# Expert numbers read in fours behind TensorE's products, and a context that arrives already transposed

### What is the reference?

```python
kv_c = kv @ W_kvc                      # 64 latent columns
q_c = q @ W_dq                         # 96 columns; q is layernorm(x)
scores = (q_nope . k_nope + rope(q_rope) . rope(k_rope)) * scale     # 16 heads
attn = softmax(where(k_ids <= seg_id and k_ids >= seg_id - 8, scores, -1e30))
x = x + (attn @ v).reshape(...) @ W_o
h = layernorm(x)
top_w, top_idx = top_k(softmax(h @ W_router), 8)      # of 64 experts; top_w normalized
g, u = h @ W_gate[e], h @ W_up[e]                     # 256 -> 96
x = x + sum over the 8 experts of top_w * (silu(g) * u) @ W_down[e]
```

### What does the change do?

In the expert stage the table has four entries ahead of the first tile in place of two, and a pass's expert numbers are read in fours: those of tiles 0 to 3 ahead of the pass's first transpose, those of the four tiles before the pass and of tiles 4 to 7, 8 to 11 and 12 to 15 each after a slot's gate and up products. A pass reads 20 numbers where it read 18. In the attention stage the context is stored in DRAM with its 256 columns as 2 x 128 on the partitions; it is loaded straight to `ctxT`, its two transposes are gone, ScalarE copies two blocks of `m4` in place of four, and the products go to blocks 2 and 3 of `m4`. The load of the next batch's context now waits for the products of this batch's.

```diff
--- before.py
+++ after.py
@@ -34,6 +34,7 @@
 NCH = 4
 XB = 8
 UNROLL = 16
+QUAD = 4
 NT = -(-((NTOK * TOPK - NE) // P + NE) // UNROLL) * UNROLL
 NCASTS = 5
 STATS = [(0, 1), (1, 4), (4, 8), (8, 12), (12, NB)]
@@ -91,8 +92,8 @@
         wdq = carve(DK * QC).rearrange("p (k c) -> p k c", k=DK)
         wk = carve(DK * P).rearrange("p (k c) -> p k c", k=DK)
         xn = carve(D)
-        ctxb = carve(D)
-        xcT = carve(4 * P).rearrange("p (k c) -> p k c", k=4)
+        ctxT = carve(DK * P).rearrange("p (k c) -> p k c", k=DK)
+        xcT = carve(DK * P).rearrange("p (k c) -> p k c", k=DK)
         qcT = carve(P)[0:QC, :]
         ktok = carve(P)
         kT = carve(P)
@@ -181,7 +182,7 @@
         cmpc = picked[:, 2:4, :]
         cum = sb("cum", [P, 3, NE])
         tmap = sb("tmap", [P, 10, 2])
-        tabi = sb("tabi", [1, 2, NT + 4], I32)
+        tabi = sb("tabi", [1, 2, NT + QUAD], I32)
 
         xt = sb("xt", [P, XB, ROW])
         outrow = [srow.rearrange("p (k r) -> p k r", k=TOPK), xt[:, :, :]]
@@ -337,7 +338,7 @@
             sp.dma_start(cst[:, :], consts).then_inc(S["ld_const"], 16)
             sp.dma_start(segi[:, :], seg).then_inc(S["ld_seg"], 16)
             sp.dma_start(xall[:, 0, :], x[0]).then_inc(S["ld_x0"], 16)
-            sp.dma_start(ctxb, ctx[0]).then_inc(S["ld_ctx"], 16)
+            sp.dma_start(ctxT, ctx[0]).then_inc(S["ld_ctx"], 16)
             for dst, src in ((wukT, w_uk_t), (wuqT, w_uq_t), (wkvcT, w_kvc_t), (wkr, w_kr)):
                 sp.dma_start(dst, src).then_inc(S["ld_w1"], 16)
             for dst, src in ((wdq, w_dq), (wk[:, :, 0:LAT], w_kvc), (wq[:, :, LAT:P], w_qr), (wrt[:, :, :], w_router)):
@@ -349,9 +350,9 @@
             def step(b, g):
                 first = isinstance(b, int) and b == -1 and g == 2
 
-                if g == 1 and live(b, 1):
-                    need(sp, S["inT_mm"], at(b, 1))
-                    sp.dma_start(ctxb, ctx[bass.ds(at(b, 1), 1), :, :].rearrange("b t d -> (b t) d")).then_inc(S["ld_ctx"], 16)
+                if g == 0 and live(b, 1) and live(b, 0):
+                    sp.wait_ge(S["qk_mm"], after(b, 0))
+                    sp.dma_start(ctxT, ctx[bass.ds(at(b, 1), 1)].rearrange("b p k t -> p (b k) t")).then_inc(S["ld_ctx"], 16)
                 if first:
                     soon = STATS[1][1]
                     sp.dma_start(xall[:, 1:soon, :], x[1:soon].rearrange("b t d -> t b d")).then_inc(S["ld_x1"], 16)
@@ -524,7 +525,7 @@
         def _(act):
 
             act.wait_ge(S["inT_mm"], 1)
-            nc.scalar.activation(xcT, m4, ACT.Copy).then_inc(S["inT_ev"], 1)
+            nc.scalar.activation(xcT, m4[:, 0:DK, :], ACT.Copy).then_inc(S["inT_ev"], 1)
 
             for h in range(NG):
                 act.wait_ge(S["fold_mm"], h + 1)
@@ -566,8 +567,8 @@
 
                 if g == 3 and live(b, 1):
                     act.wait_ge(S["qk_mm"], after(b, 1))
-                    nc.scalar.activation(qcT, m4[0:QC, 0, :], ACT.Copy).then_inc(S["qc_ev"], 1)
-                    nc.scalar.activation(ktok[:, 0:LAT], m4[:, 1, 0:LAT], ACT.Copy).then_inc(S["k_ev"], 1)
+                    nc.scalar.activation(qcT, m4[0:QC, 2, :], ACT.Copy).then_inc(S["qc_ev"], 1)
+                    nc.scalar.activation(ktok[:, 0:LAT], m4[:, 3, 0:LAT], ACT.Copy).then_inc(S["k_ev"], 1)
 
                 if cur := group(b, g, 1):
                     d, gg = cur
@@ -771,7 +772,7 @@
                 if g == 3 and live(b, 1):
                     dve.wait_ge(S["qk_mm"], after(b, 1))
                     dve.wait_ge(S["k_ev"], after(b, 1))
-                    k0 = m4[:, 1, LAT:P]
+                    k0 = m4[:, 3, LAT:P]
                     V.tensor_tensor(ktok[:, LAT:P], k0, const("cos"), ALU.mult)
                     V.tensor_tensor(kropet[:, 0:HALF], k0[:, HALF:ROT], const("sin")[:, 0:HALF], ALU.mult)
                     V.tensor_tensor(kropet[:, HALF:ROT], k0[:, 0:HALF], const("sin")[:, HALF:ROT], ALU.mult).then_inc(S["krope_b"], 1)
@@ -835,8 +836,8 @@
                 V.tensor_scalar(skip[:, c, :], (pM, pQ)[c][:, 2 * P:3 * P], const("tok"), float(SKIP), ALU.is_gt, ALU.mult)
             dve.wait_ge(S["tab_ev"], 2)
             tabr = tabf[0:1, :, :, :].rearrange("p m a c -> p m (a c)")
-            V.memset(tabi[0:1, 0, 0:2], 0)
-            V.tensor_copy(tabi[0:1, 0, 2:NT + 2], tabr[:, 0, 0:NT])
+            V.memset(tabi[0:1, 0, 0:QUAD], 0)
+            V.tensor_copy(tabi[0:1, 0, QUAD:NT + QUAD], tabr[:, 0, 0:NT])
             V.tensor_copy(tabi[0:1, 1, 0:NT], tabr[:, 1, 0:NT]).then_inc(S["tab_all"], 1)
             skipr = skip[:, :, :].rearrange("p c a -> p (c a)")
 
@@ -889,12 +890,9 @@
             def transpose_inputs(b):
 
                 pe.wait_ge(S["xn_set"], after(b, 1))
-                pe.wait_ge(S["ld_ctx"], after(b, 1) * 16)
                 need(pe, S["kT_ev"], at(b, 1))
                 for k in range(DK):
-                    T.transpose(m4[:, k, :], xn[:, k * P:k * P + P], ident)
-                for k in range(DK):
-                    last = T.transpose(m4[:, 2 + k, :], ctxb[:, k * P:k * P + P], ident)
+                    last = T.transpose(m4[:, k, :], xn[:, k * P:k * P + P], ident)
                 last.then_inc(S["inT_mm"], 1)
 
             pe.wait_ge(S["ld_const"], 16)
@@ -981,10 +979,11 @@
 
                 if g == 3 and live(b, 1):
                     pe.wait_ge(S["inT_ev"], after(b, 1))
+                    pe.wait_ge(S["ld_ctx"], after(b, 1) * 16)
                     for k in range(DK):
-                        T.matmul(m4[0:QC, 0, :], wdq[:, k, :], xcT[:, k, :], start=(k == 0), stop=(k == DK - 1))
+                        T.matmul(m4[0:QC, 2, :], wdq[:, k, :], xcT[:, k, :], start=(k == 0), stop=(k == DK - 1))
                     for k in range(DK):
-                        last = T.matmul(m4[:, 1, :], xcT[:, 2 + k, :], wk[:, k, :], start=(k == 0), stop=(k == DK - 1))
+                        last = T.matmul(m4[:, 3, :], ctxT[:, k, :], wk[:, k, :], start=(k == 0), stop=(k == DK - 1))
                     last.then_inc(S["qk_mm"], 1)
 
                 if cur := group(b, g, 3):
@@ -1031,9 +1030,12 @@
 
             held = {}
 
+            def fetch(n, q):
+                held[q] = entries(pe, 0, n * UNROLL + (q + 1) * QUAD, QUAD, NE - 1)
+
             def slot(n, j):
                 if j == 0:
-                    held["expert"] = entries(pe, 0, n * UNROLL, UNROLL + 2, NE - 1)
+                    fetch(n, 0)
 
                 if (t := tile_at(n, j, -1)) is not None:
                     p = t % NCH
@@ -1044,13 +1046,18 @@
 
                 if (t := tile_at(n, j, 0)) is not None:
                     p = t % NCH
-                    e = held["expert"][t + 2]
+                    e = held[t // QUAD][t % QUAD]
                     pe.wait_ge(S["xtT_ev"][p], tile_done(n, t))
                     for k in range(DK):
                         last = T.matmul((pE, pS)[p % 2][:, 0:2 * FF], xtT[:, p % 2, k, :],
                                         wgu[:, bass.ds(e, 1), k, :].rearrange("p e f -> p (e f)"), start=(k == 0), stop=(k == DK - 1))
                     last.then_inc(S["gu_mm"][p], 1)
 
+                if j == 0 and not early_tile(n, -1):
+                    fetch(n, -1)
+                if j % QUAD == QUAD - 1 and j < UNROLL - 1:
+                    fetch(n, j // QUAD + 1)
+
                 if (t := tile_at(n, j, 1)) is not None:
                     p = t % NCH
                     pe.wait_ge(S["hid_set"][p], tile_done(n, t))
@@ -1109,7 +1116,7 @@
     pre, ffn = "L0_xattn_W_", "L0_ffn_W_"
     arrays = {
         "x": w("x"),
-        "ctx": w("ctx_2048"),
+        "ctx": w("ctx_2048").reshape(NB, P, DK, P).transpose(0, 3, 2, 1),
         "seg": w("itok_BxS_0_1023").T,
         "consts": table(),
         "w_kvc": w(pre + "kvc").reshape(DK, P, LAT).transpose(1, 0, 2),
```

### What did one profiled run look like?

One profiled execution on the slowest core, in us unless ns is written; L12 is line 12 of the kernel. 1 busy time (PEld: TensorE's weight loads), 2 busy tenths in 40 slices (PEclk: granted clock), 3 DMA queues, 4 the chain that ended last, 5 costly groups with the idle time before them and its releaser, 6 DMA issues. The chain is left out here.

```text
span 802.0 us, 14857 instructions
## 1 busy us (share of the span) xinstructions
PE 672.4 (84%) x3995; PEld 524.3 (65%) x3996; DVE 474.3 (59%) x1602; ACT 389.1 (49%) x1451; POOL 410.7 (51%) x435
## 2 busy tenths in 40 slices
PE   4899989889888889888832499999999999999575
PEld 4466666666656656666521388888889788888364
DVE  0664876777767778778756155444445454455175
ACT  1464656565655665665610255555555555555000
POOL 1221356655545655555657166666666566666300
PEclk9998999999999999999975699999999999999799
DMA  8999322222222212222328556555555555542498
GB/s 280 233 205 191 100 86 92 66 92 83 81 79 98 89 62 90 81 79 85 123 67 247 144 156 170 148 149 157 153 166 157 138 158 160 151 105 67 186 423 334
DMA packets 67382, 114.91 MB, mean 143 GB/s; under 512 B 13699, under 2 KB 53083, under 8 KB 64992
## 3 DMA queue, kind: packets, MB, share of 16 engines
q1 hardware_dynamic: 52000, 80.90, 37.2%
q0 software_dynamic: 15360, 33.74, 11.4%
HBM read 70.20 MB, written 52.76 MB: 153 GB/s over the span
## 5 line engine op out<-in xcount | busy, mean ns | idle before, releaser
L513 POOL DMA_INDIRECT parts<-scratch,idt x192 | 187.8, 978 | 117.6 <-issue 77.6
L460 POOL DMA_INDIRECT rows<-wdn,slots x120 | 118.0, 984 | 42.0 <-issue 33.0
L847 DVE TENSOR_SCALAR idt<-xt,skip 128x1 int32<-128x1 f32 x192 | 41.0, 214 | 155.2 <-ACT act_ L604 155.2
L481 POOL TENSOR_TENSOR wdn<-wdn 128x256 f32<-128x256 f32 x64 | 46.9, 732 | 143.8 <-DVE wdn L700 143.2
L576 ACT ACTIVATE wdn<-pS,wdn 128x128 f32<-128x128 f32 x256 | 90.1, 373 | 0.0
L1050 PE MATMUL pE<-wgu,xtT 128*128 x384 | 79.6, 330 | 0.0
L1050 PE MATMUL pS<-wgu,xtT 128*128 x384 | 78.9, 328 | 0.0
L944 PEld LDWEIGHTS pS<-wdn 128*128 128x128 f32 x512 | 69.0, 196 | 15.2 <-issue 11.3
L929 PE MATMUL pQ<-wdn 96*128 96x512 f32 x128 | 74.6, 666 | 0.4 <-ACT wdn L569 0.4
L944 PE MATMUL pS<-wdn 128*128 128x128 f32 x512 | 68.9, 279 | 0.0
L998 PE MATMUL pY<-wdn 128*128 128x256 f32 x256 | 67.6, 387 | 0.3 <-ACT wdn L547 0.3
(11 more groups left out here) (192 smaller groups left out, 1432.8 us busy)
## 6 DMA issues: line engine op xcount, KB each, us to landing
xt<-rows SPq DMA_DIRECT2D x192, 129.0 KB, 2.3
wgu<-in_w_gu SPq DMA_DIRECT2D x16, 768.0 KB, 4.1
wgu<-parts SPq DMA_DIRECT2D x12, 1024.0 KB, 15.7
rows<-xt SPq DMA_DIRECT2D x8, 1032.0 KB, 13.5
wdn<-parts SPq DMA_DIRECT2D x4, 1024.0 KB, 28.8
parts<-scratch,idt POOLq DMA_INDIRECT x192
wdn<-in_ctx SPq DMA_DIRECT2D x16, 128.0 KB, 2.0
wgu<-in_w_o SPq DMA_DIRECT2D x1, 2048.0 KB, 9.4
```

What stands on the lines that cost most here:

```text
L460: nc.gpsimd.indirect_dma_start(rows.ap(), bass.IndirectOffsetOnAxis(ap=slots[:, a, k:k + 1], axis=0), outrow[a][:, k, :], None).then_inc(S ...
L481: nc.gpsimd.tensor_tensor(qs[:, gg % 2, :, LAT:P], ropet[:, 0], ropet[:, 1], ALU.add).then_inc(S["rope_set"][gg], 1)
L513: nc.gpsimd.indirect_dma_start(parts.ap(), bass.IndirectOffsetOnAxis(ap=idt[:, t % XB:t % XB + 1], axis=0), yt[:, p, :], None, bounds_chec ...
L847: V.tensor_scalar(idt[:, t % XB:t % XB + 1], xt[:, t % XB, IDC:IDC + 1], skipr[:, bass.ds(n * UNROLL + t, 1)], None, ALU.add)
```

### What were the times without the change?

| | before |
|---|---|
| median of 3 runs | 802.94 us (800.22 to 803.75) |
| profiled execution, its own time | 804.01 us |
| its span | 802.0 us |
| TensorE busy in the span | 672.4 us (84%) |
| TensorE busy, 100 to 200 us (attention) | 88.14 us of 100 |
| TensorE busy, 470 to 750 us (experts) | 260.53 us of 280, granted clock 1.00 |
| VectorE, ScalarE, GpSimd busy, 470 to 750 us | 140.81, 143.63, 180.32 us |
| DMA engines' mean busy share, 470 to 750 us | 0.50 |

### What was predicted before the run?

TensorE was taken to set the expert stage's pace, with one hole per pass. The sum was 802.9 - 9.2 (expert reads) - 2.3 (attention transposes) = 791.4 us; the forecast was 791.5 us, range 785 to 799 us.

### Faster or slower?

The edit saved 2.5% of the run time.

| | before | after |
|---|---|---|
| median of 8 runs each | 802.12 us (798.79 to 804.28) | 781.82 us (780.62 to 783.28) |
| ratio, 95% interval | | 0.9751 (0.9731 to 0.9772) |
| span of the profiled execution | 802.0 us | 780.9 us |

A forecast was written before the change was run, and what follows sets the result against it.

The forecast's parts named there:

- The step that failed: Expert stage, pass boundaries: exposed reads fall from 0.99 to 0.22 us, 0.77 us for each of twelve passes, 9.2 us.
- the reads of a pass: Expert stage, before a pass's first transpose: reading the eighteen expert numbers takes at least 0.99 us of the hole.
- the jump back: Expert stage, late pass boundaries: the loop's turn takes about 0.6 us of the 1.61 us hole.
- The gain in the attention stage: Attention stage: two transposes less per batch, 0.22 us each pair, 3.3 us over fifteen batches, counted as 2.3 us.
- the context's load: Attention stage: the load is as large as before and has most of a batch to land; no cost counted.
- The risk that was named: Expert stage: each group read costs some 0.99 us, about 0.65 us hidden; adds 16 us, giving 817 us; slower: chance 0.05.

### Why was the prediction wrong?

**What it had right.** It said that TensorE sets the expert stage's pace and stands idle once in a pass, that this hole is the reading of the expert numbers with the jump of the loop, and that reads behind a product are nearly free. The main cause of the measured gain is this: the read of eighteen numbers, 1.61 to 1.90 us long at the start of each pass, stood in the open but for a few tenths of a microsecond, and in its place a read of four, 0.33 us long, hides behind the products that TensorE still works on. With only the reads changed, the kernel took 782.05 us against 798.26 us beside it, 16.2 us; the whole change measured 20.3 us in its own runs. The same five groups of four, all ahead of a pass's first transpose, took 818.31 us against 799.08 us, of which the longer holes are 7.7 us and most of the rest is the low clock after them. So it is not enough that the reads are short; they have to stand behind products. The hole that each pass showed before, 1.0 to 1.7 us, is gone, and a pass in the middle of the stage fell from 24.55 to 23.15 us.

**The step that failed.** The prediction took 0.99 us for the reads of a pass, left 0.22 us of that exposed and left 0.6 us for the jump back, so that it gained 0.77 us for each of twelve passes, 9.2 us. A pass gained 1.3 to 1.4 us, and the stage, with its eleven boundaries, 14.2 us between its first and last transposes. The term was mis-sized by two steps. First, the hole at the first boundary was taken for the price of the reads and cut in proportion to the count. The read itself was 1.66 us long there and 1.89 us at the late boundary; the hole is only what is left of it when the work already handed to TensorE has run out. Four numbers take 0.33 us, and at the boundary without a jump they cost nothing that can be seen (the transposes stay 1.42 us apart). Second, the 0.6 us between the first hole and the late ones was taken for a jump that stays. It has two parts. The late read began at 573.9 us, 0.2 us after the last products of its slot (573.69), where the first one began at 475.9, 0.2 us ahead of them (476.12); and it was 0.2 us longer. After the change the late read still begins 0.2 us after those products (584.4 and 584.18 us) and the first one 0.2 us ahead of them (468.6 and 468.86), so the jump still holds the read back by 0.4 us, but with a short read behind it, it is nearly all covered: a late boundary is 0.23 us longer than a plain slot. With eight numbers ahead, read in 0.59 us, it is 0.48 us longer, with eighteen 1.8 us, and with five reads of four in a row 2.54 us. Why a read of eighteen is longer in most turns of the loop than outside it stays open.

The Trainium skill, in "DMA: Bandwidth & Descriptors", section "Latency and other measured facts", puts the floor of a `tensor_load` at about 600 ns. This case's traces go below it: a read of four numbers is 0.33 us long (0.327 the shortest), one of eight 0.59 us. Reads of four in a row start 0.4 to 0.8 us apart, 0.5 us on the median.

**The gain in the attention stage had another cause.** The prediction counted 2.3 us for two transposes less in each of fifteen batches, and said that the context's load had most of a batch to land. The first did not hold. With the transposes, twelve batches of the steady part took 285.40 us, and without them 285.48 us: TensorE's busy time fell by 2.05 us in a window of 250 us, and its waits for VectorE rose by 0.8 and 2.3 us. It only reached sooner the transposes of the keys and of the softmax's weights, which VectorE has to finish first. The context's load did land in time in the new kernel, 2.2 us after its issue on the median and 10.8 us in the third batch. Only in the start did the stage get shorter, by 6.2 us between the two profiles, for a reason that the prediction had not looked at: in the kernel before, the third batch's context was issued at 47.33 us behind a fill of 1 MB, landed 14.3 us later, and the transposes that need it stood 2.86 us; then the granted clock was 0.50 (1.2 GHz) for 6.2 us, which cost another 2.4 to 3.1 us. With that load alone issued one step earlier, and the transposes kept, the hole was gone. It was partly chance that it was so long in that profile: in five profiles of kernels with the attention stage of before it was 2.86, 2.67, 1.00, 0.84 and 0 us, as that load took 14.3, 14.1, 12.4, 12.2 and 9.8 us to land. With only the context's half changed the kernel took 796.9 us against 798.26, ratio 0.9986 (0.9973 to 0.9998), and a program that is the kernel before once more had 0.9988 (0.9973 to 1.0003) in the same comparison, so no gain of this half is shown in the times.

**Why the halves do not add up to 20.3 us.** The experts' half brought 16.2 us and the context's half 1.1 us by its ratio, measured against a kernel before with a median of 798.26 us. The whole change was measured against one with 802.12 us. Two profiles of the kernel before, one from each set, are 6.0 us apart in their spans (802.0 and 796.0 us). Of that, 2.3 us lie ahead of the second batch's transposes (38.11 and 35.77 us), before the hole; 0.2 us come up to the end of the hole; and 2.4 us lie in the batch after it, where one had the low clock and the other, after a hole of 2.67 us, had not; the rest comes later. So the low clock is one part and a later start another, and as these are two single profiles, what sets the 3.9 us between the medians stays open. The Trainium skill, in "TensorE: Matmul & The Clock Gate", section "What's actually happening", says that the gate's measuring is not tied to the kernel's start and that the moment of a change of clock therefore varies from run to run. That fits two holes of nearly one length with different outcomes; no run here shows the gate's own timing.

**The risk that was named.** The strongest way to slower was a fixed cost of 0.99 us for each group's read, of which 0.65 us would hide. A read of four is 0.33 us long, and behind a product in the middle of a pass it leaves the slot at 1.42 us, so that way fell with its size.

### What carries over to other kernels?

Numbers that address an engine's operands are best read in small groups behind work that this engine has already been given; the same small reads in a row ahead of the work were worse than one long read (+2.54 us against +1.8 us at a boundary). When a hole is to be divided into a part that will go and a part that will stay, look for the instruction that fills it before dividing by count: the trace of the kernel before held the reads with their own times, 1.6 to 1.9 us each, though they don't count as busy. And a hole is what queued work fails to cover, so it doesn't shrink in proportion: cut the instruction below what is covered and the whole hole goes. Before a change of layout is priced by the instructions that it removes, look at when it lets a load be issued: the two transposes were worth nothing in the steady part, and the time from issue to landing of one small load decided over a hole of 0 to 2.9 us.

### What did the runs show of the hardware?

- A read of table values from SBUF into registers of TensorE's instruction stream took 0.33 us for four numbers, 0.59 us for eight (medians) and 1.61 to 1.90 us for eighteen.
- A read of four numbers behind four gate and up products lengthened its slot by 0.25 us at the start of a pass, and a read of eight by 0.51 us; in the middle of a pass neither lengthened its slot of 1.42 us.
- The jump of the loop made the read behind it start 0.4 us later against TensorE's products (from 0.2 us ahead of the last ones to 0.2 us after their start), with eighteen numbers and with four.
- Holes of 2.1 to 2.4 us in TensorE's work at the boundaries were followed by a fall of the granted clock again and again in one run (0.76 over the 7 us around one hole), though not after one of 2.40 us. Products that take 1.13 us at the full clock took 2.08 us after a hole of 2.86 us, and 1.13 us after one of 2.67 us in another profile. In the kernel before, with holes of 1.0 to 1.7 us, the clock stayed at 1.00 from 470 to 750 us.
- A load of 128 KB issued 0.4 us after a fill of 1 MB took 9.8 to 14.3 us to land in five profiles, while such a load takes 2.0 us on the median of the kernel.
